# A graph layer's message pipeline with two macros of look-ahead, four message buffers, and sums and adds that lag two and three macros

### Which function is being tuned?

```
rbf = exp(-(distances[:, None] - centers)**2 / (2 * width**2))          # 50 centers, 0..10
cut = 0.5 * (cos(pi * distances / 10) + 1) * (distances <= 10)
W = (silu(rbf @ fw1 + fb1) @ fw2 + fb2) * cut[:, None]
messages = (h[src] @ pw + pb) * W                                       # 400000 edges, 128 features
agg = segment_sum(messages, dst, num_segments=12500)                    # dst is sorted
y = h + silu(agg @ mw1 + mb1) @ mw2 + mb2
out = layernorm(x + y)                                                  # h is x, [12500, 128], f32
```

### What was edited?

The messages and the membership matrices get four buffers in place of two. TensorE makes the first layer two macros ahead, behind the second layer of the current macro, and before that second layer it waits for the message that last read its PSUM bank; it sums macro m - 2. VectorE adds macro m - 3 and reads the window starts of that macro just before. The node work of a chunk moves two macros later on every engine. For chunks 22 and 23 parts of it now lie behind the loop: the first product of chunk 23 on TensorE, and the residual and statistics of chunk 22 on VectorE. Ahead of each later radial unit ScalarE waits for the unit before.

```diff
+SUM_LAG, ADD_LAG = 2, 3
+MESSAGES = 4
...
-    return NODE_AFTER[hi - 1] + 5, i - lo
+    return NODE_AFTER[hi - 1] + 7, i - lo
...
-        message = sb("message", [P, 2, 512])
-        member = sb("member", [P, 2, MACRO, WINDOW])
+        message = sb("message", [P, MESSAGES, 512])
+        member = sb("member", [P, MESSAGES, MACRO, WINDOW])
...
             def radial(p, unit, parity, loads, macros=MACRO):
+                if p is main and unit > 0:
+                    act.wait_ge(p.rbf_ready, unit)
...
-                    if i < LAST and m == after + 2:
+                    if i < LAST and m == after + 4:
                         node_silu(i)
...
-                    if m == after + 3:
+                    if m == after + 5:
                         node_second(i)
-                    if m == after + 2:
+                    if m == after + 4:
                         pe.wait_ge(main.added, ADDED_BY[after] + 1)
                         node_first(i)
...
-            first_layer(main, 0, 0, 1)
+
+            for m in range(2):
+                first_layer(main, m, 0, 1)
             for m in range(MACROS):
-                if m + 1 < MACROS:
-                    first_layer(main, m + 1, (m + 1) // MACRO % 2, (m + 1) // MACRO + 1)
+                if m >= 2:
+                    pe.wait_ge(main.msg_ready, m - 1)
                 second_layer(main, m, m)
-                if m >= 1:
-                    sum_tiles(m - 1)
+                if m + 2 < MACROS:
+                    first_layer(main, m + 2, (m + 2) // MACRO % 2, (m + 2) // MACRO + 1)
+                if m >= SUM_LAG:
+                    sum_tiles(m - SUM_LAG)
                 prepare(m)
                 nodes(m)
...
+            sum_tiles(MACROS - 2)
             sum_tiles(MACROS - 1)
+            pe.wait_ge(main.added, ADDED_BY[NODE_AFTER[LAST - 1]] + 1)
+            node_first(LAST - 1)
             node_second(LAST - 1)
...
-                    if m == after + 4:
+                    if m == after + 6:
                         residual(i)
                         statistics(i)
...
                 for t in range(MACRO):
-                    if m >= 1 and t < len(before_starts):
-                        add_tile(m - 1, t, before_starts[t])
+                    if m >= ADD_LAG and t < len(starts):
+                        add_tile(m - ADD_LAG, t, starts[t])
                     make_member(m + 1, t)
-                before_starts = starts
-                starts = window_starts(m + 1)
+                if m + 1 >= ADD_LAG:
+                    starts = window_starts(m + 1 - ADD_LAG)
             m = MACROS - 1
             for t in range(MACRO):
-                add_tile(m - 1, t, before_starts[t])
+                add_tile(m - ADD_LAG, t, starts[t])
             messages(main, m, m, m % SLOT_MACROS, 64 * (m // SLOT_MACROS + 1))
-            for t in range(MACRO):
-                add_tile(m, t, starts[t])
+            for j in range(m - ADD_LAG + 1, MACROS):
+                starts = window_starts(j)
+                for t in range(MACRO):
+                    add_tile(j, t, starts[t])
+            residual(LAST - 2)
+            statistics(LAST - 2)
             residual(LAST - 1)
             statistics(LAST - 1)
             roots(LAST - 2, 2)
```

More of the change, by code:

```diff
@@ L866, in sum_tiles @@
                     last = nc.tensor.matmul(ps_sum[m % 2][:, at:at + WINDOW],
-                                            message[:, m % 2, t * P:(t + 1) * P], member[:, m % 2, t, :],
-                                            start=(t % n == 0), stop=(t % n == n - 1))
+                                            message[:, m % MESSAGES, t * P:(t + 1) * P],
+                                            member[:, m % MESSAGES, t, :], start=(t % n == 0), stop=(t % n == n - 1))
                 last.then_inc(main.summed, 1)
@@ L961, in _ @@
                                     last = nc.tensor.matmul(
-                                        ps_sum[0][:, 0:WIDE], message[:, j % 2, t * P:(t + 1) * P],
+                                        ps_sum[0][:, 0:WIDE], message[:, j % MESSAGES, t * P:(t + 1) * P],
                                         gathered[:, UNIT + MACRO * t:UNIT + MACRO * (t + 1), :],
@@ L1235, in make_member @@
                 c += t
-                V.tensor_scalar(member[:, m % 2, t, :], iota_f[:, 0:WINDOW], dst_tab[k % 2][:, c:c + 1],
+                V.tensor_scalar(member[:, m % MESSAGES, t, :], iota_f[:, 0:WINDOW], dst_tab[k % 2][:, c:c + 1],
                                 cut_tab[k % 2][:, c:c + 1], ALU.is_equal, ALU.mult)
@@ L1241, in messages @@
                 dve.wait_ge(p.gathered[slot], gathers)
-                V.tensor_tensor(message[:, n % 2, :], ps_w[n % 2][:, :],
+                V.tensor_tensor(message[:, n % MESSAGES, :], ps_w[n % 2][:, :],
                                 gathered[:, MACRO * slot:MACRO * (slot + 1), :].rearrange("p t f -> p (t f)"),
@@ L1345, in _ @@
                 make_member(0, t)
-            starts = window_starts(0)
             for m in range(MACROS - 1):
```

### What does the profiler show before the change?

One profiled execution on the slowest core, in us unless ns is written; L12 is line 12 of the kernel. 1 busy time (PEld: TensorE's weight loads), 2 busy tenths in 40 slices (PEclk: granted clock), 3 DMA queues, 4 the chain that ended last, 5 costly groups with the idle time before them and its releaser, 6 DMA issues.

```text
span 813.5 us, 11661 instructions
## 1 busy us (share of the span) xinstructions
PE 587.3 (72%) x3556; PEld 508.4 (62%) x3609; DVE 530.3 (65%) x1900; ACT 356.9 (44%) x487; POOL 578.9 (71%) x636
## 2 busy tenths in 40 slices
PE   6945786686775587858639778675698788678873
PEld 6834675576664576757528766564587667567752
DVE  5755983776944656878447469973777456447565
ACT  7986343233330543324135354163345543535722
POOL 6037777777777777777777777777777777777760
PEclk9986999597996797879959989899899999979986
DMA  8964452435113332331244322134432432342352
GB/s 268 324 218 157 139 157 83 102 85 119 47 52 94 105 90 71 83 82 53 79 119 124 115 74 69 49 86 128 125 105 81 141 100 74 115 123 69 83 79 70
DMA packets 52529, 88.26 MB, mean 109 GB/s; under 512 B 11402, under 2 KB 28528, under 8 KB 52460
## 3 DMA queue, kind: packets, MB, share of 16 engines
q0 software_dynamic: 18896, 38.97, 19.0%
q1 hardware_dynamic: 33468, 48.47, 18.7%
q10 hardware_dynamic: 96, 0.00, 0.0%
HBM read 71.64 MB, written 15.76 MB: 107 GB/s over the span
## 4 chain that ended last, share of the span: by engine, by line
POOL 58%; issue 20%; DMA 9%; ACT 4%; DVE 3%; PE 3%; SPq 1%; POOLq 0%; DVEq 0%; ACTq 0%
POOL gathered L609 58%; DMA gathered<-proj_rows,src_tab 4%; DMA dist_bc<-tile_dist 2%; ACT x_t L663 1%; ACT x_ring L689 1%; DVE message L1242 1%; PE ps_w L855 1%; DMA pw_sb<-in_L_gnn_pw 1%; DMA x_ring<-in_x 1%; DMA proj_rows<-x_ring 1%; PE ps_sum L866 1%; PE ps_h L846 1%; PE ps_w L795 1%; DMA tile_dist<-row_dist 0%; ACT square L708 0%
## 5 line engine op out<-in xcount | busy, mean ns | idle before, releaser
L609 POOL DMA_INDIRECT gathered<-proj_rows,src_tab x564 | 558.6, 990 | 184.1 <-issue 167.6
L866 PE MATMUL ps_sum<-member,message 128*128 128x64 f32 x1128 | 164.6, 294 | 113.1 <-DVE message L1242 112.9
L1242 DVE TENSOR_TENSOR message<-ps_w,gathered 128x512 f32<-128x512 f32 x141 | 97.2, 689 | 210.8 <-DMA gathered<-proj_rows,src_tab 160.6
L866 PEld LDWEIGHTS ps_sum<-member,message 128*128 128x128 f32 x1128 | 153.6, 211 | 125.7 <-DVE message L1242 125.5
L846 PE MATMUL ps_h<-rbf,fw_halves 128*128 128x256 f32 x564 | 173.5, 437 | 11.4 <-ACT rbf L711 11.4
L855 PEld LDWEIGHTS ps_w<-fw_sb,act_t 128*128 128x128 f32 x1128 | 168.7, 214 | 20.6 <-issue 5.2
L855 PE MATMUL ps_w<-fw_sb,act_t 128*128 128x128 f32 x1128 | 166.2, 296 | 18.2 <-ACT act_t L716 14.3
L716 ACT ACTIVATE act_t<-ps_h 128x512 f32<-128x512 f32 x141 | 81.9, 594 | 199.9 <-PE ps_h L846 199.4
L1236 DVE TENSOR_SCALAR member<-iota_f,dst_tab,cut_tab 128x64 f32<-128x64 f32 x564 | 160.7, 327 | 0.9 <-issue 0.5
L846 PEld LDWEIGHTS ps_h<-rbf,fw_halves 128*128 128x128 f32 x564 | 111.9, 216 | 34.7 <-issue 23.9
L1258 DVE TENSOR_TENSOR agg<-agg,ps_sum 128x64 f32 x372 | 79.7, 214 | 15.0 <-PE ps_sum L866 5.9
(11 more groups left out here) (157 smaller groups left out, 472.4 us busy)
## 6 DMA issues: line engine op xcount, KB each, us to landing
dist_bc<-tile_dist SPq DMA_DIRECT2D x70, 204.0 KB
gathered<-proj_rows,src_tab POOLq DMA_INDIRECT x564, 3.6
x_ring<-in_x SPq DMA_DIRECT2D x25, 250.0 KB
x_ring<-in_x SPq DMA_DIRECT2D x24, 256.0 KB, 4.6
proj_rows<-x_ring SPq DMA_DIRECT2D x24, 256.0 KB, 4.1
out_nodes<-x_ring SPq DMA_DIRECT2D x22, 250.0 KB
piece<-slot_tables SPq DMA_DIRECT2D x12, 128.0 KB, 2.3
slot_tables<-emptied SPq DMA_DIRECT2D x3, 438.0 KB, 6.3
```

The costliest lines, as they stand in the source:

```text
L609: nc.gpsimd.indirect_dma_start(out=gathered[:, slot, :], out_offset=None, in_=proj, in_offset=bass.IndirectOffsetOnAxis(ap=table[:, c:c + ...
L866: last = nc.tensor.matmul(ps_sum[m % 2][:, at:at + WINDOW], message[:, m % 2, t * P:(t + 1) * P], member[:, m % 2, t, :], start=(t % n == ...
L1242: V.tensor_tensor(message[:, n % 2, :], ps_w[n % 2][:, :], gathered[:, MACRO * slot:MACRO * (slot + 1), :].rearrange("p t f -> p (t f)"), ...
```

### How long did it take before?

| what | value |
|---|---|
| time, median of 3 | 815.38 us (814.6 to 816.94) |
| profiled execution, its own time | 815.21 us |
| its span | 813.5 us |
| TensorE busy | 587.3 us (72%) |
| VectorE busy | 530.3 us (65%) |
| ScalarE busy | 356.9 us (44%) |
| GpSimd busy | 578.9 us (71%) |
| mean granted clock of TensorE | 0.869 |

### What was expected?

The prediction took the reworked stage to be bound by GpSimd's gathers; 5.8 us of longer tail plus 0.5 for register loads minus 0.5 saved gave 5.8 us on 815.4, so 821.2 us, range 818.2 to 824.0.

### Did it help?

Run time went up by 1.4%.

The changed kernel takes 827.0 us (median of 8 runs, 824.05 to 829.32) against 815.92 us (median of 10, 813.95 to 817.22) for the kernel before: a ratio of 1.014, 95% interval 1.012 to 1.0159, slower by 11.1 us. The forecast was 821.2 us, with a range that ended at 824.0.

The account below looks back on a forecast made before the run.

Parts of the forecast that it names:

- GpSimd's gathers bound the loop, so freeing TensorE's waits for messages gives almost nothing: Main loop: GpSimd's 564 gathers of 990 ns bind; its message waits beyond the usual gap leave some 1.3 us to save.
- TensorE's 112.9 us of waits before the sums are slack; the change takes 0.5 us from this stretch: Main loop: TensorE's freed waits are slack behind the gathers, so the change takes about 0.5 us from the end.
- The tail grows by 5.8 us and 0.5 us for register loads: Behind the last message: chunk 24's residual starts 5.8 us later; register loads for three macros' window starts add 0.5 us.
- Chunk 23's chain: Behind the last adds, ahead of residual 23: first product about 1.3 us, activation 0.7, second product 1.3 to 2, and hops.
- Gathers shorten as VectorE's bursts move: Main loop, strongest opposing case: gathers above their 952 ns median (some 22 us) shorten, giving about 812.5 us; faster 0.05.

### Why was the prediction right on the direction and too low on the size?

The kernel became slower because the change gives TensorE and VectorE more to finish behind the last gather (24.6 us from there to the end before, 32.7 after), and because the adds' third macro of delay takes TensorE's lead away (first to last gather 734.9 us before, 738.3 after). The time went from 815.9 to 827.0 us; with two things put back (adds two macros after the message instead of three; chunk 22's residual and chunk 23's first product ahead of the last message and sums) it was 817.4 us, 1.0012 of before (0.9988 to 1.0036), although look-ahead, buffers and later node work stayed. Each of the two alone gave 822.3 us. The profile of the kernel with both put back has 29.5 us behind the last gather and 733.5 us ahead of it, so part of the longer end was still there and the loop was 1.4 us shorter than before, for a reason not found.

- **"GpSimd's gathers bound the loop, so freeing TensorE's waits for messages gives almost nothing": right.** No kernel with the look-ahead came out ahead. The first to the last gather took 735.7 and 734.1 us before and 733.0 us with the look-ahead and adds two later, and the waits for messages that could be saved beyond the usual gap were 1.2 us.
- **"TensorE's 112.9 us of waits before the sums are slack; the change takes 0.5 us from this stretch": this step failed, and it is the main part of the miss (3.9 us of the 5.8 between forecast and measured time, by the profiles).** The change did not leave that slack alone; it put a different wait in its place. Sums have two PSUM banks, so the sums of macro m - 2 need the adds of macro m - 4. With adds three macros late these are issued in VectorE's step m - 1 (its pass of the loop for macro m - 1), behind that step's message, table and node work; with adds two late they are issued a step earlier. TensorE's sums waited 105.7 us for adds, everything behind them in its order came late, and messages waited 151.7 us for the second layer instead of 47.5. Each gather needs the message of four macros back: its waits beyond the 0.3 us gap, added up from the timeline, grew from 1.2 and 1.4 us in the two profiles of before to 3.6 and 4.6, and first to last gather from 734.9 to 738.3 us on average: +3.4 us, where -0.5 was forecast. 2.8 us of it are these waits; 0.5 are the gathers' own durations, within their scatter. With the adds two macros late instead, and nothing else changed, the waits for the second layer fell to 59.3 us, the gathers' waits beyond the gap to 0.9, that stretch to 733.0, and the time to 822.3 us. The Trainium skill, page "PSUM — Partial Sum Buffer", section "Engine vs sequencer instructions", states that matmuls start and complete in program order; the trace agrees: where the sums waited 4.09 us for adds, the node product and the second layer behind them in the program ran behind them on the engine too. The Trainium skill, page "Perfetto Trace Analysis", section "Matmuls", advises rotating PSUM banks so that one group's evacuation overlaps the next group's matmuls; with two banks the sums waited 27.6 us for adds in all when the adds came a step earlier, and 105.7 us when they came a step later. More banks for the sums were not tried.
- **"The tail grows by 5.8 us and 0.5 us for register loads": right in sum, with its terms shifted.** From the last message to the end it grew by 6.1 us on average, where 6.3 was put. Three groups of adds ended 5.15 us after the last message (5.8 forecast); the two loads of window starts between them cost 0.35 us each. Chunk 23's chain was mis-sized: from residual 22 to residual 23 it took 6.0 us where 4.8 was put, since its first product took 2.00 us, not 1.3, and its second with the bias 2.4 us (811.24 to 813.64), above the 1.3 to 2 that was allowed. TensorE had waited 1.84 us and 2.79 us before them, and the granted clock there was 0.50, the 1.2 GHz level, after 1.00 up to 804 us:

```profile
798.00:804.00 6.00, 4.04 (x34) 1.00 0.45 99
804.00:812.00 8.00, 3.84 (x13) 0.69 0.04 17
812.00:820.00 8.00, 5.69 (x19) 0.50 0.12 36
```

  (Stretch, its length, TensorE busy with its matmuls, granted clock, DMA share, GB/s.) In the second profile of the changed kernel the clock was back at the end: the last chunk's second product took 1.04 us instead of 1.91, and residual 24 came 15.3 us after the last message instead of 15.9. With chunk 22's residual and chunk 23's first product put ahead of the last message and sums, residual 24 followed the last message by 10.3 us instead of 15.9 and the time was 822.3 us. With the node work's delay alone, and sums and adds as before, it was 822.7: that delay is enough to push chunk 23's chain behind the last adds.
- **What the forecast left out: the last message comes later.** It took the last message at its old time, 795.88. The message follows the last gather by 8.8 us instead of 6.8, and by 9.9 us with the node work's delay alone. In all six profiles of kernels with that delay it is 8.8 us or more, in both of the kernel before 6.9 or less. That it works through stores and loads moved in among the last gathers is read from the traffic (in the 10 us up to the last gather 0.26 to 0.29 MB in the changed kernel and 0.76 with the delay alone, nothing before) and is not shown: no run moved the stores alone. In five of the six profiles the last message did not itself wait for its rows. The message before it was late already, by 1.8 to 4.4 us behind the last gather instead of just ahead of it, and VectorE's own work followed.
- **"Gathers shorten as VectorE's bursts move": did not happen.** Their mean was 991 ns after 990, and 988 after 987 in the second profiles.

In the sum -0.5 + 6.3 stood for what was 3.4 + 2.0 + 6.1 in the spans (with 0.5 of scatter at the start, 12.0; 11.1 by the medians of the timed runs).

### What carries over to other kernels?

Slack read from a trace belongs to the order of work it was measured in. When a stage is delayed by a step, follow each buffer it frees. With B buffers and a consumer L steps behind the producer, B - L steps of lead are left by this count; here, with two banks, the sums waited 27.6 us for adds made in the same step and 105.7 us for adds made one step behind. Other numbers of banks were not tried. In an in-order queue everything behind the waiting instruction loses that lead too. Look-ahead did not pay in this loop, which another engine bounds, while its drain cost time: count how many steps of each stage lie behind the last input, and allow there for small matmuls at the lower clock.

### What did the runs show of the hardware that was not expected?

TensorE's eight small matmuls for chunk 23 took 1.92 us in the drain, at a granted clock of 0.50 (the 1.2 GHz level), with waits of only 1.84, 2.79 and 0.77 us between the groups ahead of them. They took 1.04 us where they ran between other work, and 1.04 us too behind the loop when the chunk's first product was put ahead of the last sums (granted clock 1.00 from 804 to 812 us there). A gather's rows landed 3.6 us after the issue at the median before and 3.5 us after the change, and in both kernels 9.1 us at most.
